# A vision tower's patch stage with its outer blocks on column quarters, both image halves in step, and its loads split anew

**Profile.** The page is one execution under the profiler, slowest core; times in us unless marked ns, Lnnn a source line. Parts: engine busy times, 40 slices in busy tenths (PEclk is TensorE's granted clock), DMA queues, the critical chain, the costliest instruction groups (busy, mean ns, idle before and its releaser), DMA issues. The chain is left out here.

```text
span 856.4 us, 17406 instructions
## 1 busy us (share of the span) xinstructions
PE 650.5 (76%) x5907; PEld 491.5 (57%) x5907; DVE 340.1 (40%) x883; ACT 308.9 (36%) x741; POOL 282.7 (33%) x294
## 2 busy tenths in 40 slices
PE   0989977198999995548994896397748976783876
PEld 0434454068999994323873796255527844562775
DVE  0005854942222222214336121135363424857564
ACT  0026526134665662216213464154321215322341
POOL 0000101347755277350002633523137271003750
PEclk9999999558999995588985798597568986986898
DMA  8930000146999961000003891100047810016660
GB/s 236 335 119 1 4 3 1 53 170 197 354 366 347 334 214 46 15 1 0 4 2 104 288 337 55 34 0 2 20 129 228 247 51 12 1 74 235 204 200 27
DMA packets 60307, 108.07 MB, mean 126 GB/s; under 512 B 8580, under 2 KB 37060, under 8 KB 59476
## 3 DMA queue, kind: packets, MB, share of 16 engines
q1 hardware_dynamic: 53076, 93.50, 32.7%
q0 software_dynamic: 7168, 13.72, 5.5%
HBM read 92.92 MB, written 14.26 MB: 125 GB/s over the span
## 5 line engine op out<-in xcount | busy, mean ns | idle before, releaser
L562 PE MATMUL banks<-f_xTt,f_w 128*128 128x128 f32 x1152 | 159.6, 284 | 8.9 <-DVE f_sums L2942 8.9
L542 POOL DMA_INDIRECT f_rows<-z_rows,f_ids x144 | 136.3, 947 | 83.3 <-PE banks L554 41.5
L562 PEld LDWEIGHTS banks<-f_xTt,f_w 128*128 128x128 f32 x1152 | 146.8, 200 | 12.4 <-issue 10.6
L609 ACT ACTIVATE f_hid<-banks,f_w 128x128 f32<-128x128 f32 x352 | 100.4, 368 | 78.8 <-PE banks L562 78.8
L571 PE MATMUL banks<-f_w,f_hid 128*128 128x128 f32 x800 | 109.4, 278 | 1.2 <-DVE f_hid L2769 0.8
L571 PEld LDWEIGHTS banks<-f_w,f_hid 128*128 128x128 f32 x800 | 98.6, 193 | 4.6 <-issue 3.4
L704 POOL DMA_INDIRECT f_got<-y_rows,f_slot_i x80 | 78.2, 978 | 66.7 <-POOLq L699 32.0
L637 DVE COPY f_y<-banks 128x128 f32<-128x128 f32 x112 | 32.7, 292 | 144.1 <-PE banks L571 144.1
L422 POOL TENSOR_TENSOR f_tile_hot<-f_tile_hot,token_h 104x640 f16<-104x640 f16 (+2 forms) x10 | 20.2, 2039 | 163.2 <-DVE f_tile_hot L462 163.1
L620 ACT ACTIVATE f_silu<-banks 128x512 f32<-128x512 f32 (+1 forms) x56 | 28.3, 505 | 81.4 <-PE banks L562 80.3
L742 PE MATMUL banks<-small,f_summed 104*128 104x104 f32 x80 | 24.4, 453 | 38.9 <-DVE f_summed L726 38.0
(11 more groups left out here) (444 smaller groups left out, 1018.0 us busy)
## 6 DMA issues: line engine op xcount, KB each, us to landing
f_w<-in_f_experts SPq DMA_DIRECT2D x88, 514.0 KB, 5.2
f_w<-in_f_experts SPq DMA_DIRECT2D x24, 384.0 KB
f_w<-in_f_w SPq DMA_DIRECT2D x32, 256.0 KB
y_rows<-f_y SPq DMA_DIRECT2D x112, 64.0 KB, 4.2
y_rows<-zero SPq DMA_DIRECT2D x1, 4096.0 KB, 27.1
f_down<-in_f_w SPq DMA_DIRECT2D x1, 4096.0 KB, 12.8
f_rows<-z_rows,f_ids POOLq DMA_INDIRECT x144
z_rows<-f_ztok SPq DMA_DIRECT2D x4, 520.0 KB
```

Of the source, the lines that this page charges most:

```text
L542: pool.indirect_dma_start(r.rows[j % r.ring][:], None, core.z_rows, bass.IndirectOffsetOnAxis(ap=r.ids[:, j:j + 1], axis=0)).then_inc(r.ro ...
L562: mm = nc.tensor.matmul(core.bank[2 + b % 2][:, m * SLOTS:(m + 1) * SLOTS], r.w[b % UN][:, m * D:(m + 1) * D], r.xT[b % 2][:], start=True, ...
L609: nc.scalar.activation(r.hid[b % 2][:, m, :], core.bank[2 + b % 2][:, m * SLOTS:(m + 1) * SLOTS], func, bias=r.w[b][:, 2 * r.hm * D + m:2 ...
```

**Starting point.**

| what | value |
|---|---|
| time, median of 3 runs (lowest, highest) | 851.77 us (851.4, 862.31) |
| the profiled execution's own time | 858.24 us |
| its span in the trace | 856.4 us |
| granted TensorE clock, mean over the span | 0.844 |
| TensorE matmuls busy | 650.5 us, 76% |
| TensorE weight loads busy | 491.5 us, 57% |
| VectorE busy | 340.1 us, 40% |
| ScalarE busy | 308.9 us, 36% |
| GpSimd busy | 282.7 us, 33% |
| patch matmuls from `first`, 128x512, x48 | 23.8 us busy, 20.8 us idle ahead of them, ended by the load of `other` |

**Computes.**

```python
def _L0_tok_ref(x, W_main, b_main, W_sx, b_sx, W_sy, b_sy, ln_g, ln_b):
    ...
    def proj(img, W, b):
        return jnp.einsum('bnf,of->bno', _patchify(img), W) + b
    main = proj(x, W_main, b_main)
    xl = proj(_shift2d(x, 0, -SHIFT), W_sx, b_sx)
    xr = proj(_shift2d(x, 0, SHIFT), W_sx, b_sx)
    yu = proj(_shift2d(x, -SHIFT, 0), W_sy, b_sy)
    yd = proj(_shift2d(x, SHIFT, 0), W_sy, b_sy)
    tok = jnp.concatenate([main, xl, xr, yu, yd], axis=-1)
    ...
h = _L0_tok_ref(x, ...)
h = jnp.concatenate([jnp.broadcast_to(cls_tok, (h.shape[0], 1, h.shape[2])), h], axis=1)
...
```

**Change tried.** The stage is rewritten. A class of 64 features needs only the four inner blocks, and each pair of outer blocks feeds one group of 16 features. The outer blocks are now multiplied with weights of 32 columns, each into its own quarter of the rows of a PSUM bank (bank 4 for the upper half, 5 for the lower), four quarters one behind the other; ScalarE and VectorE copy these banks to SBUF, and one more product with `tok_fold` adds them into the bank of the inner blocks (6 and 7). `other` holds the 64 remaining features of the upper half of the image on partitions 0 to 63 and those of the lower half on 64 to 127, and the products from it alternate between the two halves. The weights are split into `tok_w1`, loaded first, and `tok_w2`, which comes with the first piece of the constants behind the blocks of `first`; the program no longer waits for a load ahead of the stage. Six matmuls on a cleared tile come ahead of the first load's wait. The bias of the lower half moves from ScalarE to VectorE, and VectorE's four casts move behind the layer norm. The 1024 token columns are the same.

```diff
@@ -49,7 +49,8 @@
 
 
 PACK = [
-    [("centre", D), ("mean", D), ("ident", D), ("tok_w", 18 * D), ("tok_b", 1), ("tok_g", 1), ("tok_beta", 1), ("cls", 1)],
+    [("centre", D), ("mean", D), ("ident", D), ("tok_w2", 768), ("tok_fold", D), ("tok_b", 1), ("tok_g", 1), ("tok_beta", 1),
+     ("cls", 1)],
     [("a0_wpair", 4 * (4 * 64 + 2)), ("a0_wv", 512), ("a0_wo", 512), ("a0_g", 1), ("a0_b", 1), ("a0_far", 32), ("a0_half", 32)],
     [("f0_g", 1), ("f0_b", 1), ("f0_gates", 32 + G0 * E0), ("f0_gg", D), ("f0_gb", D), ("f0_b2", D),
      ("not_earlier", TW), ("ones", D), ("iota", D), ("index", 16), ("token", TILES), ("lane", 1), ("lane32", 1)],
@@ -61,6 +62,7 @@
     [("a3_g", 1), ("a3_wuv", 640), ("a3_buv", 5), ("a3_bv_row", 256), ("a3_gamma", 2), ("a3_beta", 2),
      ("a3_bias", POS), ("a3_wo", 2 * D), ("a3_bo", 1), ("rope_cos", POS), ("rope_sin", POS), ("rope_swap", D)],
     [("f3_gate", E3)],
+    [("tok_w1", 768)],
 ]
 AT, PIECE = {}, []
 _at = 0
@@ -758,36 +760,63 @@
 
 
 
-OFFSETS = [(y, x) for y in range(-1, 3) for x in range(-1, 3) if 0 <= y <= 1 or 0 <= x <= 1]
 BF = 192
-
-PAIRS = [(y, x) for y, x in OFFSETS if (y, x + 1) in OFFSETS and (x % 2 if 0 <= y <= 1 else x == 0)]
 BS = 2 * GRID + 2
+INNER = [(0, 0), (0, 1), (1, 0), (1, 1)]
+OUTER = [[(0, -1), (1, -1)], [(-1, 0), (-1, 1)], [(0, 2), (1, 2)], [(2, 0), (2, 1)]]
 
 
 def stage_tok(nc, core):
+
     st = Stage(nc, "tok")
     sb, sem = st.sb, st.sem
+    ROWS = GRID + 2
     first = sb("first", [D, BS, BS, IMGS])
-    other = sb("other", [D, BS, BS, IMGS])
-    blocks_loaded, tok_ready, tok_biased, cls_set, cls_written = map(
-        sem, ["blocks_loaded", "tok_ready", "tok_biased", "cls_set", "cls_written"])
-    blocks_loaded2 = sem("blocks_loaded2")
+    other = sb("other", [D, ROWS, BS, IMGS])
+    outer = [sb(f"outer{q}", [D, 512]) for q in range(2)]
+    warm = sb("warm", [D, 512])
+    upper_loaded, lower_loaded, other_loaded, warm_set = map(
+        sem, ["upper_loaded", "lower_loaded", "other_loaded", "warm_set"])
+    first_done, outer_ready, outer_copied, inner_done, tok_ready, upper_set, lower_set, cls_set, cls_written = map(
+        sem, ["first_done", "outer_ready", "outer_copied", "inner_done", "tok_ready", "upper_set", "lower_set", "cls_set",
+              "cls_written"])
     n0, a0 = core.norms, core.affines
     core.norms += NC_
     core.affines += NC_
-    half = GRID * GRID * IMGS // 2
-    top = 2 * GRID // 2 + 2
+    n_half = GRID * GRID * IMGS // 2
+    W1 = len(PACK) - 1
+
+    def taps(src, q0, y, x, rows=slice(0, D)):
+        return src[rows, GRID * q0 + y + 1:GRID * q0 + y + GRID:2, x + 1:x + 2 * GRID:2, :]
+
+    def inner_w(i):
+        return slice(i * D, (i + 1) * D)
+
+    def outer_w(n, j):
+        at = len(INNER) * D + (n * 4 + j) * 32
+        return slice(at, at + 32)
+
+    def half(q):
+        return slice(q * 64, (q + 1) * 64)
+
+    def strip(j):
+        return slice(j * 32, (j + 1) * 32)
 
     with nc.Block() as block:
         @block.sync
         def _(sp):
-            b, half_f = core.dram["blocks"], BF - D
-            for rows, loaded in ((slice(0, top), blocks_loaded), (slice(top, BS), blocks_loaded2)):
-                sp.dma_start(first[:, rows], b[0:D, rows]).then_inc(loaded, 16)
-                sp.dma_start(other[0:half_f, rows], b[D:BF, rows]).then_inc(loaded, 16)
-                sp.dma_start(other[half_f:D, rows, 0:BS - 1], b[D:BF, rows, 1:BS]).then_inc(loaded, 16)
-            load_small(core, sp, range(1, len(PACK)))
+            b = core.dram["blocks"]
+            load_small(core, sp, (W1,))
+            sp.dma_start(first[:, 0:ROWS], b[0:D, 0:ROWS]).then_inc(upper_loaded, 16)
+            sp.dma_start(first[:, ROWS:BS], b[0:D, ROWS:BS]).then_inc(lower_loaded, 16)
+            load_small(core, sp, (0,))
+            for q in range(2):
+                sp.dma_start(other[half(q)], b[D:BF, GRID * q:GRID * q + ROWS]).then_inc(other_loaded, 16)
+            load_small(core, sp, range(1, W1))
             sp.wait_ge(core.zero_set, 1)
             sp.dma_start(core.z_rows[T:T + SLOTS], core.zero[:]).then_inc(core.zero_stored, 16)
             sp.dma_start(core.y_rows.rearrange("(j p) d -> p j d", p=SLOTS),
@@ -796,44 +825,83 @@
 
         @block.tensor
         def _(pe):
+            w1, w2 = core.w("tok_w1"), core.w("tok_w2")
+            pe.wait_ge(warm_set, 1)
+            for _ in range(6):
+                nc.tensor.matmul(core.bank[0], warm[:, 0:D], warm[:], start=True, stop=True)
+            pe.wait_ge(core.small_loaded[W1], 16)
+            for q, loaded in enumerate((upper_loaded, lower_loaded)):
+                pe.wait_ge(loaded, 16)
+                for n in range(2):
+                    for j in range(4):
+                        nc.tensor.matmul(core.bank[4 + q][strip(j), :], w1[:, outer_w(n, j)], taps(first, q, *OUTER[j][n]),
+                                         start=(n == 0), stop=False)
+                for i, (y, x) in enumerate(INNER):
+                    mm = nc.tensor.matmul(core.bank[6 + q], w1[:, inner_w(i)], taps(first, q, y, x),
+                                          start=(i == 0), stop=False)
+                mm.then_inc(first_done, 1)
             pe.wait_ge(core.small_loaded[0], 16)
-            for q, loaded in enumerate((blocks_loaded, blocks_loaded2)):
-                pe.wait_ge(loaded, 48)
-                work = [(first, o) for o in OFFSETS] + [(other, o) for o in PAIRS]
-                for n, (src, (y, x)) in enumerate(work):
-                    rows = slice(GRID * q + y + 1, GRID * q + y + GRID, 2)
-                    cols = slice(x + 1, x + 2 * GRID, 2)
-                    mm = nc.tensor.matmul(core.bank[6 + q][:, 0:half], core.w("tok_w")[:, n * D:(n + 1) * D],
-                                          src[:, rows, cols, :], start=(n == 0), stop=(n == len(work) - 1))
-                mm.then_inc(tok_ready, 1)
-            ln_pe(core, pe, n0, core.z, lambda c: (pe.wait_ge(tok_biased, 2), pe.wait_ge(cls_set, 1)), first=True)
+            pe.wait_ge(other_loaded, 32)
+            pe.wait_ge(first_done, 2)
+            for n in range(2):
+                for j in range(4):
+                    for q in range(2):
+                        mm = nc.tensor.matmul(core.bank[4 + q][strip(j), :], w2[half(q), outer_w(n, j)],
+                                              taps(other, 0, *OUTER[j][n], half(q)), start=False, stop=(n == 1))
+                        if n == 1:
+                            mm.then_inc(outer_ready, 1)
+            for i, (y, x) in enumerate(INNER):
+                for q in range(2):
+                    mm = nc.tensor.matmul(core.bank[6 + q], w2[half(q), inner_w(i)], taps(other, 0, y, x, half(q)),
+                                          start=False, stop=False)
+                    if i == len(INNER) - 1:
+                        mm.then_inc(inner_done, 1)
+            pe.wait_ge(inner_done, 2)
+            pe.wait_ge(outer_copied, 2)
+            for q in range(2):
+                nc.tensor.matmul(core.bank[6 + q], core.w("tok_fold"), outer[q][:], start=False,
+                                 stop=True).then_inc(tok_ready, 1)
+
+            def ready(c):
+                pe.wait_ge(upper_set, 1)
+                pe.wait_ge(cls_set, 1)
+                if c:
+                    pe.wait_ge(lower_set, 1)
+            ln_pe(core, pe, n0, core.z, ready, first=True)
 
         @block.scalar
         def _(act):
             act.preload_act_table(RROOT)
-            for q in range(2):
-                act.wait_ge(tok_ready, q + 1)
-                nc.scalar.activation(core.z[:, IMGS + q * half:IMGS + (q + 1) * half], core.bank[6 + q][:, 0:half],
-                                     ACT.Identity, bias=core.col("tok_b")).then_inc(tok_biased, 1)
+            act.wait_ge(core.small_loaded[0], 16)
+            act.wait_ge(outer_ready, 8)
+            nc.scalar.copy(outer[0][:], core.bank[4]).then_inc(outer_copied, 1)
+            act.wait_ge(tok_ready, 1)
+            nc.scalar.activation(core.z[:, IMGS:IMGS + n_half], core.bank[6], ACT.Identity,
+                                 bias=core.col("tok_b")).then_inc(upper_set, 1)
             ln_act(core, act, n0)
             ln_affine_act(core, act, n0, core.h, core.x, core.col("tok_g"), core.col("tok_beta"))
 
         @block.vector
         def _(dve):
+            nc.vector.memset(warm[:], 0.0).then_inc(warm_set, 1)
             nc.vector.memset(core.zero[:], 0.0).then_inc(core.zero_set, 1)
             nc.vector.memset(core.ones_h[:], 1.0)
             dve.wait_ge(core.small_loaded[0], 16)
             cls = core.col("cls").broadcast_to([D, IMGS])
             nc.vector.tensor_copy(core.z[:, 0:IMGS], cls).then_inc(cls_set, 1)
+            dve.wait_ge(outer_ready, 8)
+            nc.vector.tensor_copy(outer[1][:], core.bank[5]).then_inc(outer_copied, 1)
+            dve.wait_ge(tok_ready, 2)
```

(23 more changed lines are left out.)

**Outcome.** Change in run time: -2.8%.

The changed kernel takes 831.08 us (median of 4 runs, 828.3 to 834.63) beside 852.25 us for the kernel before: a ratio of 0.9723, 95% interval 0.9673 to 0.9772, or 21.2 us by the medians. The profiled execution took 829.62 us, its span is 827.8 us, and its mean granted TensorE clock is 0.839.

What follows compares the result with a forecast made beforehand. Loads until 20.76 us, then products until 54.74 us, bound the patch stage, all on the path. First product at 9 to 11 us plus 17 to 24 us of products: norm near 31 us, 24.5 us less; 827 us, between 820 and 836.

Steps and rivals of the forecast that it cites:

- the two limits of the stage: Patch stage: TensorE waits for loads until 20.76 us, then does nothing but patch products until 54.74 us.
- The prediction's range of 0.87 to 1.2 us for four of them: Outer blocks' products: four quarters side by side cost about one product of 0.87 us, up to 1.4 of one.
- the worst case that it named: Patch stage: quarters and row halves don't overlap, 50 products of 0.87 us, end near 54 us, about 856 us; slower 0.02.
- 10 to 11 us earlier: First product's loads: 0.39 MB of weights and 1440 KB of blocks, issued near 2 us, land at 9 to 11 us.
- one rate of 300 to 350 GB/s and an end near 21 us: Loads behind the first blocks: 1.2 MB, 0.7 MB of constants and 1.5 MB follow at about that rate.
- 17 to 24 us of products: Patch stage's products: inner, outer and fold products sum to 17 to 24 us, against 34 us.
- the 1.7 to 3.5 us for the outer products from the remaining 64 features: Patch stage: cost of the outer blocks' quarter products from `other`, beside 3.5 to 4.9 us from `first`.
- the factor of 1.4: Outer blocks' products: the most that four quarters side by side cost, in units of one product.
- The open term: Inner products from `other`: 3.5 us if the two row halves overlap, 7.0 us if not.
- the whole 2.9 us of slow start: Start of the products: the first half's 2.9 us loss is spent by six matmuls while the loads run.
- 24.5 us off at the norm: Layer norm behind the patch stage: starts near 31 us in place of 55.52 us, 24.5 us less.
- the stage's gain passes to the end as it is: Stages behind the patch stage: they wait for nothing in it but its end; 827 us expected.

**Why the prediction was right, and where its terms were off.**

The prediction said 827 us, between 820 and 836 us; measured were 831.08 us. It named the two limits of the stage, the loads ahead of the first product and the products behind it, and said that both shrink and that all of it lies on the path.

**The main cause is that the outer blocks' products share TensorE by four.** With the outer blocks put back to full width, and nearly all else of the change kept, the norm behind the patch stage started at 42.13 us in place of 27.46 us, and the kernel took 849.73 us: 0.9946 of the time before, where the whole change reaches 0.9723. From the first product to the norm 13.33 us more passed, 12.73 us of them busy TensorE. Four products of 32 columns side by side cost 0.96 us in the changed kernel's trace, where one of 128 columns costs 0.87 us in a long row. The earlier first product gives 12.07 us of the norm's 28.06 us, and the 2.66 us that are left are close to the 2.92 us that the first half lost to its slow start in the kernel before. The prediction's range of 0.87 to 1.2 us for four of them held, with the lower half of it right, and the worst case that it named, quarters that don't overlap, did not come. The Trainium skill, page "TensorEngine Tiling (Array Packing)", section "Theoretical Speedup", gives up to 4 times for a dimension of 32 or less. The trace stays a little below that: 4 x 0.87 / 0.96 = 3.6 times, or 3.8 times if the 1.85 us from the start of the quarters' row to that of the next are counted (0.93 us for four).

**The earlier loads are the second cause.** The prediction put the first product 10 to 11 us earlier, at 9 to 11 us; it came 12.07 us earlier, at 8.69 us. Loading all the first constants ahead of the stage and waiting for them, as before, moved it back by 5.55 us: the first blocks landed some 4.0 us later, and the lead of matmuls on the cleared tile, which then began at 6.62 us, kept TensorE busy beyond that. Loading the remaining 64 features right behind the first blocks, and waiting for them before the first product, moved it back by 6.96 us. In both runs the norm moved by at least as much, so the loads do not hide behind products. Taking the wait for the constants out of the kernel before brought the first product only 1.89 us and the norm 2.57 us forward, since there the first product needs 4.3 MB in any case. For the loads behind the first blocks the prediction had one rate of 300 to 350 GB/s and an end near 21 us; they ran at over 400 GB/s up to 12 us and at 184 to 246 GB/s behind it, and the last that the stage needs landed near 19.5 us. That its end was nearly right is two errors of the rate that cancel.

**The stretch of products was sized rightly, at the low end.** Forecast were 17 to 24 us of products; from the first product to the norm 18.77 us passed. The upper end was a little low by its own terms: the 1.7 to 3.5 us for the outer products from the remaining 64 features leave out the factor of 1.4 that the prediction allowed for quarters, with which they would reach 4.9 us. They took 1.95 us. The open term was whether the two image halves, on different rows of TensorE, run at the same time: 3.5 us for their inner products if so, 7.0 us if not. They do, at 3.70 us. An order with one half behind the other slowed these products only to 5.52 us, because TensorE began the second half's before the first half's were done; where one half ran by itself, TensorE took one weight load every 0.43 us, and two in that time where the halves alternate.

**The lead of matmuls was a little oversized.** Forecast was that it removes the whole 2.9 us of slow start. Without it the slow start did cost 2.83 us, but the first product came at 8.07 us in place of 8.69 us, so the lead is worth 2.20 us at the norm in this pair of traces. In three other traces with the lead in its place it ran from 1.92 us to 8.8, 10.0 and 10.2 us, and in the last two the first product followed it without any wait for a load, at 9.93 and 10.03 us, so that some 0.9 us of its worth are left there. In the first of these two nothing ahead of the first product was changed, so single traces of the start differ by at least 1.24 us.

**The step that the medians do not bear out is that the stage's gain passes to the end as it is.** The prediction took 24.5 us off at the norm and 24.5 us off the time. The norm came 28.06 us earlier, and the medians fell by 21.2 us (19.4 to 27.9 us by the interval). The two errors lie on opposite sides and partly cancel, so it is in part luck that the forecast came so near. In the two traced executions nothing was lost in sum (28.60 us less span), though the kernel before was traced in an execution 6.0 us above its median; but the attention stretch took 90.93 us in place of 84.33 us, at a granted clock of 0.92 in place of 0.98, and two later stretches gave 6.2 us back. It does not take the rewritten patch stage to make the attention slow: the kernel before with only its wait for the constants taken out had 89.95 us there at a granted clock of 0.91. Nor does it take loads that run into that stretch: the changed kernel with full-width outer blocks, which moved 3 GB/s there, had 90.27 us at 0.89. The granted clock falls at other places from one trace to the next: in the changed kernel's it was 0.78 from 34.87 to 42.72 us, right behind the first norm, where the kernel before kept 1.00 for 63 us. It also differs between executions of one kernel: among the fast of the 13 further runs of the kernel before, its mean was 0.854 in the one of 846.5 us and 0.838 in the one of 858.08 us. But of the eight traced kernels only the kernel before had the short attention stretch, in its one trace; the seven others had 88.7 to 96.2 us. Whether a few us are lost on average when the norm starts earlier stays open: the rest behind the norm, the median time less the traced start of the norm, was 796.7 us before (800.1 us by the 855.64 us of 13 further runs) and 803.6 us after, but 802.6 to 807.6 us in the four variants that were timed four times or more, without any order by the norm's start, and 802.4 us in the single run of the kernel before without its wait, whose norm starts almost as late as before.

**What to carry to other kernels.**

Where a product fills only 16 or 32 of its columns with weights that are not zero, put four of them on the quarters of a bank, and pay one product to fold them: here the outer blocks took 5.8 us on the quarters and 2.0 us in the fold, where at full width they took two thirds of 31.3 us, 20.9 us. Begin with the part of a sum whose operands land first, and let nothing stand in the queue ahead of them that the first product doesn't need. Size a lead of idle matmuls so that it ends before the first load lands; a lead that runs past it, here by 0.62 us and more, delays the work that it was to quicken.

**What was unexpected of the hardware.**

The loads onto 64 partitions moved at half the rate. In the changed kernel the two loads of the remaining features, one on partitions 0 to 63 and one on 64 to 127, ran at 184 to 246 GB/s from 12 to 19.5 us, where the loads onto 128 partitions ahead of them ran at over 400 GB/s, and they landed just as the first products ended. The DMA engines were no less busy for it: from 10.5 to 19.5 us their share is 1.02 at 250 GB/s, from 3 to 10.5 us 1.01 at 414 GB/s. The Trainium skill, page "SBUF — State Buffer", section "Door 1: The DMA port swizzle", says that partitions 0 to 63 reach only half of the 16 ports, and 64 to 127 the other half; the trace agrees, and shows that two such loads one behind the other do not make up for it.

TensorE's clock fell to the lower of its two levels after an idle stretch. Where the first product waited for all features, TensorE had ended its lead at full speed (nine records in the 3.49 us up to 8.69 us, against five in the 3.28 us from 1.92 us), then stood idle from 8.76 to 15.65 us; the windows of that run show the granted clock after it:

```profile
15.65:18.87 3.22, 3.22 (x16) 0.65 (x17) 0.00 (x0) 0.00 (x0) 0.00 (x0) 0.56 0.98 405
18.87:22.00 3.13, 3.13 (x12) 1.44 (x8) 0.17 (x1) 0.00 (x0) 0.00 (x0) 1.00 1.01 416
```

The first eight quarter products took 3.29 us in place of 1.92 us at 0.56, near the level of 1.2 GHz; from 18.87 us on the clock was 1.00, the level of 2.4 GHz. At the very start of an execution the column doesn't show this: in the kernel before it reads 1.00 from 20.76 to 24 us, where four records took 3.24 us, 0.81 us each in place of 0.44 us.
